# A scan kernel with a mixture of experts behind it: expert choice on logits, small layer norm terms on ScalarE, earlier gating, and eight more scatters inside the scan

## What was changed

- Experts are chosen by the two largest logits, not probabilities. `shift` and `share` on VectorE are gone; ScalarE takes the exponentials later, tile by tile, with their sums, and `weigh` makes the two weights.
- `minus` and `less`, small layer norm terms of the early chunks, move from VectorE to ScalarE.
- `spots` has four operations in place of seven.
- Gating tasks stand closer together; the count and the list of group 1 move from behind the scan into it, with 8 of the 24 scatters of group 1. The interval between scatters in the scan goes from 27/8 to 8/3 units. After the scan, group 2's steps stand one or two pairs earlier, and VectorE reads answers from pair 20 on, not 22.
- Buffers of the attention stage are padded so that each begins on a line of 128 bytes; in the fused stage the large buffers are allocated first.

```diff
@@ -79,6 +80,17 @@
 
     def sb(self, name, shape, dt=F32):
         return self.ctx.enter_context(self.nc.sbuf_tensor(f"{self.prefix}_{name}", shape, dt))
+
+    def line(self, name, shape, dt=F32):
+
+        size = 2 if dt == BF16 else 4
+        for n in shape[1:]:
+            size *= n
+        tensor = self.sb(name, shape, dt)
+        size += -size % ROOM
+        if size % LINE:
+            self.sb(f"{name}_end", [P, (LINE - size % LINE) // 4])
+        return tensor
 
     def psum(self, name, shape, dt=F32):
...
-        far = [sp.sb(f"far{s}", [P, 3, WIN], BF16) for s in range(2)]
+        stage = [sp.line(f"stage_{n}", [P, S]) for n in "qk"]
+        qs = [sp.line(f"qs{s}", [P, S], F32R) for s in range(3)]
...
@@ -830,7 +842,22 @@
 
     with nc.cleanup_on_exit(), ExitStack() as ctx:
         sp = Space(nc, ctx, "ffn")
+        begin = sp.sb("begin", [P, 24])
+        hi = sp.sb("hi", [P, 2, KT, CH], F32R)
...
@@ -1627,7 +1640,7 @@
 GROUP_FIRST = (0, 8, 20)
 PAIR_FIRST = (0, 18, 40)
 PAIRS_ALL = sum(GROUP_LIST) // 2
-BY_SCALAR = 22
+BY_SCALAR = 20
 MAXT, MAXL = max(GROUP_TILES), max(GROUP_LIST)
 
 
@@ -1675,22 +1688,28 @@
 
 
 
-TURNED_BACK_AT = (1, 3, 26, 28, 52)
-TURNED_AT = (15, 19, 41, 45, 65)
-HIDDEN_AT = (17, 21, 43, 47, 67)
+TURNED_BACK_AT = (1, 3, 22, 24, 44)
+TURNED_AT = (12, 16, 34, 38, 53)
+HIDDEN_AT = (14, 18, 36, 40, 55)
 LOGIT_CHUNKS = ((0, 1), (2, 3), (4,), (5, 6, 7))
-LOGITS_AT = (24, 50, 70)
-
-SQUARED_AT = (6, 8, 31, 33, 57)
+LOGITS_AT = (20, 42, 57)
+COUNTED_AT = (27, 63)
+
+SQUARED_AT = (4, 6, 26, 28, 47)
 SPREAD_CHUNKS = ((0, 1), (2, 3), (4,))
-SPREAD_AT = (10, 35, 59)
-NORMALISED_AT = (13, 15, 39, 41, 62)
+SPREAD_AT = (8, 30, 49)
+NORMALISED_AT = (10, 12, 32, 34, 51)
 
 LATE_BACK_AT = (2, 4, 6)
-LATE_TURNED_AT = (8, 10, 12)
-LATE_HIDDEN_AT = (9, 11, 13)
-LATE_SPREAD_AT = (5, 7, 9)
-LATE_LOGITS_AT = 15
+LATE_TURNED_AT = (7, 9, 11)
+LATE_HIDDEN_AT = (8, 10, 12)
+LATE_SPREAD_AT = (5, 7, 8)
+
+WHOLE = float(2 ** 23)
+LATE_LOGITS_AT = 14
+
+EARLY_SCATTERS = 8
+SCATTERED_AT = [31 + 8 * n // 3 for n in range(2 * GROUP_TILES[0] + EARLY_SCATTERS)]
 
 
 def ahead(g):
...
+        total_exp, minus_top = mx.sb("total_exp", [P, MAXT]), mx.sb("minus_top", [P, MAXT])
         top = mx.sb("top", [P, NT, 8])
         topi, topf = mx.sb("topi", [P, MAXT, 8], U32), mx.sb("topf", [P, MAXT, 2])
         mine = mx.sb("mine", [P, 2, MAXT, E2])
         both = mx.sb("both", [P, MAXT + 1, E2], BF16)
-        number, rounds = mx.sb("number", [P, E2], I32), mx.sb("rounds", [P, E2])
-        upto, before = mx.sb("upto", [P, E2]), mx.sb("before", [P, E2])
+        rounds = mx.sb("rounds", [P, E2])
+        upto = mx.sb("upto", [P, 1 + E2])
         work = mx.sb("work", [P, MAXL * E2])
         place_f = mx.sb("place_f", [P, 2, MAXT])
         place = [mx.sb(f"place{h}", [P, 2, GROUP_TILES[h]], U32) for h in range(NG3)]
...
@@ -2075,10 +2095,9 @@
                 for q in range(len(LOGITS_AT)):
                     if ahead(g) == LOGITS_AT[q]:
                         logits(q)
-                if ahead(g) == 36:
-                    count(0)
-                if ahead(g) == 94:
-                    count(1)
+                for grp in range(2):
+                    if ahead(g) == COUNTED_AT[grp]:
+                        count(grp)
             turn_rows(0)
...
@@ -2170,10 +2189,14 @@
 
             def square(c, s):
 
+                if s == 0:
+                    tiles = slice(TPC * c, TPC * (c + 1))
+                    eng.wait_ge(z_copied, 2 * c + 2)
+                    nc.scalar.activation(minus[:, tiles], sums[:, tiles], ACT.Copy, scale=-1.0 / D).then_inc(minus_ready, 1)
                 eng.wait_ge(minus_ready, c + 1)
                 for n in (2 * (2 * c + s), 2 * (2 * c + s) + 1):
                     after(eng, squared, n - 1)
-                    nc.scalar.activation(junk[:, n % 2 * D:(n % 2 + 1) * D], x3[:, n], ACT.Square, bias=minus[:, n:n + 1],
+                    nc.scalar.activation(hTs[:, c % 2, n % 2 * D:(n % 2 + 1) * D], x3[:, n], ACT.Square, bias=minus[:, n:n + 1],
                                          accum_out=squares[:, n:n + 1]).then_inc(squared, 1)
...
             def normalise(c, s):
-                eng.wait_ge(less_ready, 1 + [c in chunks for chunks in SPREAD_CHUNKS].index(True))
+                eng.wait_ge(rstd_ready, 1 + [c in chunks for chunks in SPREAD_CHUNKS].index(True))
+                for n in (2 * (2 * c + s), 2 * (2 * c + s) + 1):
+                    ins = nc.scalar.activation(less[:, n:n + 1], minus[:, n:n + 1], ACT.Copy, scale=rstd[:, n:n + 1])
+                ins.then_inc(less_ready, 1)
+                eng.wait_ge(less_ready, 2 * c + s + 1)
                 for n in (2 * (2 * c + s), 2 * (2 * c + s) + 1):
                     ins = nc.scalar.activation(x3[:, n], x3[:, n], ACT.Identity, bias=less[:, n:n + 1], scale=rstd[:, n:n + 1])
...
-            def exponent(h):
-                eng.wait_ge(shifted, h + 1)
-                p = pr[h % 2][:, 0:GROUP_TILES[h]]
-                nc.scalar.activation(p, p, ACT.Exp).then_inc(exp_ready, 1)
+            def exponents(h):
+
+                tiles, first = GROUP_TILES[h], GROUP_FIRST[h]
+                eng.wait_ge(top_ready, h + 1)
+                nc.scalar.activation(minus_top[:, 0:tiles], top[:, first:first + tiles, 0], ACT.Copy, scale=-1.0).then_inc(minus_top_ready, 1)
+                eng.wait_ge(minus_top_ready, h + 1)
+                nc.scalar.activation(top[:, first:first + tiles, 2], top[:, first:first + tiles, 2], ACT.Exp)
+                for n in range(tiles):
+                    ins = nc.scalar.activation(pr[h % 2][:, n], pr[h % 2][:, n], ACT.Exp, bias=minus_top[:, n:n + 1], accum_out=total_exp[:, n:n + 1])
+                ins.then_inc(exp_ready, 1)
 
             def read_rows(p):
                 eng.wait_ge(turned, p + 1)
...
@@ -2371,15 +2404,20 @@
                 add(g)
                 for n in range(GROUP_TILES[0]):
                     for k in range(2):
-                        if ahead(g) == 40 + 27 * (2 * n + k) // 8:
+                        if ahead(g) == SCATTERED_AT[2 * n + k]:
                             scatter(0, n, k)
+                for n in range(GROUP_TILES[1]):
+                    for k in range(2):
+                        if 2 * n + k < EARLY_SCATTERS and ahead(g) == SCATTERED_AT[2 * GROUP_TILES[0] + 2 * n + k]:
+                            scatter(1, n, k)
             for n in range(GROUP_TILES[1]):
                 for k in range(2):
-                    after(eng, rowsT_ready, 1 + 13 * (2 * n + k) // (2 * GROUP_TILES[1]))
-                    scatter(1, n, k)
+                    if 2 * n + k >= EARLY_SCATTERS:
+                        after(eng, rowsT_ready, 1 + 11 * (2 * n + k - EARLY_SCATTERS) // (2 * GROUP_TILES[1] - EARLY_SCATTERS))
+                        scatter(1, n, k)
             for n in range(GROUP_TILES[2]):
                 for k in range(2):
-                    after(eng, rowsT_ready, 21 + 14 * (2 * n + k) // (2 * GROUP_TILES[2]))
+                    after(eng, rowsT_ready, 19 + 14 * (2 * n + k) // (2 * GROUP_TILES[2]))
                     scatter(2, n, k)
             gather(0, 35, 10)
...
 
-            def less_sum(c):
-
-                tiles = slice(TPC * c, TPC * (c + 1))
-                eng.wait_ge(z_copied, 2 * c + 2)
-                nc.vector.tensor_scalar(minus[:, tiles], sums[:, tiles], -1.0 / D, None, ALU.mult).then_inc(minus_ready, 1)
-
             def inverse_early(q):
                 tiles = slice(TPC * SPREAD_CHUNKS[q][0], TPC * (SPREAD_CHUNKS[q][-1] + 1))
                 eng.wait_ge(std_ready, q + 1)
-                step(nc.vector.reciprocal(rstd[:, tiles], std[:, tiles]))
-                nc.vector.tensor_tensor(less[:, tiles], minus[:, tiles], rstd[:, tiles], ALU.mult).then_inc(less_ready, 1)
+                nc.vector.reciprocal(rstd[:, tiles], std[:, tiles]).then_inc(rstd_ready, 1)
 
             def moments(c):
                 after(eng, var_ready, c - HELD)
...
                 eng.wait_ge(lg_ready, q + 1)
+                if h == 2:
+                    eng.wait_ge(exp_ready, 1)
                 nc.vector.tensor_tensor(pr[h % 2][:, n:n + tiles], spare[:, 0:tiles * E2].rearrange("p (n e) -> p n e", e=E2), along(b2[:], tiles),
                                         ALU.add).then_inc(lg_read, 1)
-
-            def shift(h):
-                tiles = GROUP_TILES[h]
-                p = pr[h % 2][:, 0:tiles]
-                eng.wait_ge(lg_read, len(LOGIT_CHUNKS) - len(GROUP_TILES) + h + 1 if h > 0 else 1)
-                step(nc.vector.tensor_reduce(red[:, 0:tiles], p, AX, ALU.max))
-                nc.vector.tensor_tensor(p, p, over(red[:, 0:tiles], tiles), ALU.subtract).then_inc(shifted, 1)
-
-            def share(h):
-                tiles = GROUP_TILES[h]
-                p = pr[h % 2][:, 0:tiles]
-                eng.wait_ge(exp_ready, h + 1)
-                step(nc.vector.tensor_reduce(red[:, 0:tiles], p, AX, ALU.add))
```

(174 more changed lines are left out.)

11 lines of the change are left out of this document (removed).

## The computation

```python
# scan (L1_attn): dt, Bt, Ct are projections of u
A_bar = jnp.exp(dt[..., None] * A)
B_bar = (A_bar - 1.0) / A * Bt
x_in = B_bar * u[..., None]
def step(h, inp):
    a_t, x_t, c_t = inp
    h = a_t * h + x_t
    return (h, jnp.sum(c_t * h, axis=-1))
_, ys = jax.lax.scan(step, h0, xs)
y = jnp.moveaxis(ys, 0, 1) + D_skip * u
...
# mixture of experts (L1_ffn): xf is the normalised u + y
h = jax.nn.gelu(xf @ wg1 + bg1, approximate=False)
logits = (h @ wg2 + bg2)[:, :E]
probs = jax.nn.softmax(logits, axis=-1)
top_vals, top_idx = jax.lax.top_k(probs, K)
gates = jnp.zeros((N, E), xf.dtype).at[jnp.arange(N)[:, None], top_idx].set(top_vals)
def body(y, eb):
    We_e, be_e, g_e = eb
    return (y + g_e[:, None] * (xf @ We_e + be_e), None)
y, _ = jax.lax.scan(body, y0, (We, be, gates.T))
```

## Baseline

| | before |
|---|---|
| median of 3 runs | 2602.61 us (2598.61 to 2603.9) |
| profiled execution | 2609.33 us, span 2607.2 us |
| PE busy | 2448.7 us (94%) |
| DVE busy | 1933.1 us (74%) |
| ACT busy | 1434.4 us (55%) |
| POOL busy | 1110.5 us (43%) |
| mean granted TensorE clock | 0.976 |

### Profiler output for the unedited kernel

The page is one execution under the profiler, slowest core; times in us unless marked ns, Lnnn a source line. Parts: engine busy times, 40 slices in busy tenths (PEclk is TensorE's granted clock), DMA queues, the critical chain, the costliest instruction groups (busy, mean ns, idle before and its releaser), DMA issues. The chain is left out here.

```text
span 2607.2 us, 43116 instructions
## 1 busy us (share of the span) xinstructions
PE 2448.7 (94%) x15059; PEld 1546.6 (59%) x15059; DVE 1933.1 (74%) x3974; ACT 1434.4 (55%) x2608; POOL 1110.5 (43%) x1092
## 2 busy tenths in 40 slices
PE   8999999999999999989999997999999999998882
PEld 4433333333333333367777775888888777886762
DVE  3777777777777776165766665999999989895256
ACT  3466666666666666544444454656666676654220
POOL 3522222222222222101000001899999887896354
PEclk9999999999999999999999998999999999999996
DMA  8533333333333331200000000111111131225685
GB/s 250 166 71 69 72 80 61 59 59 59 59 59 59 59 59 59 85 25 17 17 17 17 17 26 29 49 61 61 57 53 61 67 114 62 71 75 167 209 257 163
DMA packets 117583, 200.53 MB, mean 77 GB/s; under 512 B 16900, under 2 KB 75320, under 8 KB 114168
## 3 DMA queue, kind: packets, MB, share of 16 engines
q1 hardware_dynamic: 107000, 176.80, 25.5%
q0 software_dynamic: 6144, 16.79, 2.0%
q10 hardware_dynamic: 4224, 4.19, 0.5%
HBM read 114.44 MB, written 78.79 MB: 74 GB/s over the span
## 5 line engine op out<-in xcount | busy, mean ns | idle before, releaser
L644 ACT ACTIVATE ssm_in_dt<-att_s 128x512 f32<-128x512 f32 (+3 forms) x1280 | 610.1, 535 | 348.2 <-PE att_s L541 183.5
L733 DVE TENSOR_REDUCE att_partmax<-att_s 128x1 f32<-128x512 f32 x768 | 494.1, 686 | 112.7 <-PE att_s L515 66.3
L541 PE MATMUL att_s<-att_qs,att_ks 49*128 49x512 f32 (+3 forms) x1280 | 435.4, 420 | 16.1 <-ACT ssm_in_dt L644 13.8
L515 PE MATMUL att_s<-att_ks,att_qs 49*128 49x512 f32 (+3 forms) x1280 | 435.7, 425 | 4.0 <-DVE att_qs L723 4.0
L541 PEld LDWEIGHTS att_s<-att_qs,att_ks 49*128 49x128 f32 x1280 | 207.8, 185 | 380.5 <-ACT ssm_in_dt L644 307.5
L1957 PE MATMUL ssm_ps<-ssm_hi,ssm_halves 128*128 128x512 f32 x1024 | 407.2, 398 | 14.0 <-DVE ssm_lo L2402 7.1
L1958 PE MATMUL ssm_ps<-ssm_lo,ssm_halves 128*128 128x512 f32 x1024 | 401.2, 392 | 0.0
L1959 PE MATMUL ssm_ps<-ssm_hi,ssm_halves 128*128 128x512 f32 x1024 | 401.2, 392 | 0.0
L432 POOL TENSOR_SCALAR_AFFINE_SELECT ssm_in_dt<-ssm_in_dt 128x256 f32<-128x256 f32 x256 | 104.0, 406 | 620.5 <-ACT ssm_in_dt L644 561.6
L2335 POOL TENSOR_TENSOR ssm_cc<-ssm_cc,ssm_h 128x512 f32<-128x512 f32 x256 | 332.5, 1299 | 74.9 <-DVE ssm_h L2431 64.0
L584 PE MATMUL att_o_ps<-ssm_in_dt,att_vst 128*32 128x512 f32 (+3 forms) x2560 | 340.7, 542 | 5.3 <-ACT ssm_in_dt L644 5.3
(11 more groups left out here) (331 smaller groups left out, 3693.2 us busy)
## 6 DMA issues: line engine op xcount, KB each, us to landing
qk_halves<-ssm_in_dt SPq DMA_DIRECT2D x64, 256.0 KB, 2.9
scan_halves<-ssm_halves SPq DMA_DIRECT2D x32, 512.0 KB, 2.9
ssm_halves<-scan_halves SPq DMA_DIRECT2D x32, 512.0 KB, 3.4
moe_sorted<-att_hidden SPq DMA_DIRECT2D x31, 512.0 KB, 9.8
moe_answers<-ssm_cc SPq DMA_DIRECT2D x62, 256.0 KB
att_far<-bias_tables SPq DMA_DIRECT2D x96, 136.0 KB, 8.7
att_stage_q<-qk_halves SPq DMA_DIRECT2D x96, 128.0 KB, 4.3
att_stage_k<-qk_halves SPq DMA_DIRECT2D x96, 128.0 KB, 5.9
```

The source lines that it names most:

```text
L515: mm = nc.tensor.matmul(s1[:, S1_BANK[at], 0:hi - lo], qs[p % 3][half(b, ROWS), I * P:(I + 1) * P], ks[p % 3][half(b, ROWS), lo:hi], start ...
L541: mm = nc.tensor.matmul(s2[:, turn % RING, 0:hi - lo], ks[p % 3][half(b, ROWS), J * P:(J + 1) * P], qs[p % 3][half(b, ROWS), lo:hi], start ...
L644: nc.scalar.activation(prob[:, b, step % 2, x * CH + lo:(x + 1) * CH], s2[:, turn % RING, 0:CH - lo], ACT.Exp, scale=1.0 / HD).then_inc(s2 ...
L733: nc.vector.tensor_reduce(most, piece, AX, ALU.max).then_inc(s1_read, 1)
```

## Measured

About level: a run takes 0.5% more time than it did.

The changed kernel takes 2618.89 us (median of 10 runs, 2614.73 to 2621.7) against 2605.8 us for the kernel before beside it (10 runs): a ratio of 1.005 with a 95% interval of 1.0038 to 1.0061. It is slower by about 13 us. The profiled execution took 2620.54 us, its span is 2618.8 us.

What follows compares the result with a forecast made beforehand. The prediction took VectorE, TensorE and GpSimd as nearly full in the late scan, with TensorE idling behind it. Gains of 3 (scan) + 8 + 2 (idle time behind) = 13 us off 2602.6 gave 2590 us, between 2576 and 2601.

Steps and rivals of the forecast that it cites:

- The step that failed first: Late scan: eight more GpSimd scatters, near 10 us, about fill its slack over 60 units; scan ends 2 to 4 us earlier.
- a saving of some 20 us: Late scan, 96 units: small operations taken off VectorE, estimated at some 20 us, which the scan can't give back.
- The row of 2.57 us for a small product: Late scan: profile row of one small VectorE operation taking 2.57 us, cited for the operations the change takes off VectorE.
- the 3 us which the forecast took from the scan: Late scan: ends only some 2 to 4 us earlier, entered in the sum as 3 us.
- 10 us were to come back: Expert stage behind the scan: TensorE idle time recovered, about 8 us in the second idle stretch plus 2 in the first.
- the forecast 6 to 10: Behind the scan: group 2's scatters, the first waiting until 2438.66, come 6 to 10 us earlier, in a less dense burst.
- The way to lose: Late scan: GpSimd becomes the limit, eight scatters lengthen it by 10 us, about 2609 us; chance of slower 0.08.

## Looking back

### Why the prediction was wrong

The forecast was 2590 us with a range to 2601; the kernel takes 2618.89 us, 0.5% slower than before and not 0.5% faster.

**The main cause** is group 1's work inside the scan: its choice and list on VectorE, packed into units 59 to 67 (weights at 70), together with eight more scatters on GpSimd. With both put back where they stood, at the end of the scan and behind it, and the rest of the change kept, the kernel took 2604.11 us: 14.8 us less. Either half can be defused and most of the loss goes: with the scatters alone put back it took 2606.28 us, with the list steps spread over units 61 to 88 and the scatters kept it took 2604.75 us. The scatters need the list, so they can't be tried without it. The list inside the scan without the scatters takes 7.2 us (packed) or 8.1 us (spread) of the stage from the first of the 96 scans to GpSimd's last add, and 2.2 or about 6 us of the kernel. The scatters on top add 10.1 us to the stage when the steps are packed and 3.3 us when they are spread. (The interval of group 0's scatters went with these eight from 27/8 to 8/3 units and is in these numbers.)

**How it costs.** That stage grew from 301.76 to 320.42 us: 8.27 us are GpSimd's scatters, 10.39 us are time in which GpSimd waits, mostly for scans. VectorE's small list operations take 2.67 us in place of 0.18, or 3.73 in place of 1.08, while GpSimd's multiplies and adds run; VectorE falls behind, TensorE stops up to 2.70 us at a time since it may be only two units ahead, and the following scans come late. With the eight scatters out the same two operations took 0.18 and 1.24 us, and VectorE was busy 5.5 us less in the stage (277.69 to 272.18). So the scatters charge VectorE as well as GpSimd. Behind the scan GpSimd still has adds to do (it ends 13.53 us after the last scan's begin, not 5.87) and TensorE waits 6.07 us for one of them.

**The step that failed first** was that eight more scatters, near 10 us, are about what GpSimd's slack leaves, so that the scan ends 2 to 4 us earlier. The scatters were sized well (8.27 us measured). The room for them was not: the last scan began 9.3 us later than before, not 2 to 4 us earlier, and GpSimd's last add came 17.0 us later. Its idle time was 40 us in the 302 us of the stage before, and 29.5 us of that ended with a scan of VectorE, so it depended on VectorE, which the scatters also slow. Taken out alone, they gave back 10.06 us of the stage, 7.44 of them GpSimd's own work: none of it had been absorbed. That isn't a law of the idle time: with the list steps spread, GpSimd's waits shrank by 5.67 us when the scatters were put in, and the 8.96 us of work lengthened the stage by only 3.29.

**The second failure** was to book VectorE's side of the change as a saving of some 20 us. The list of group 1 came into the scan, its choice moved in it from units 77 to 91 to units 43 to 60, and the sum had no term for the list. VectorE's busy time in the stage went from 277.42 to 277.69 us; with group 1's steps put back it was 269.94. The row of 2.57 us for a small product showed the price that such operations have there; it was read as a reason to expect much from removing them, and not as the price of those that move in. The saving was too large as well: with group 1 and the gating schedule as before, VectorE has 9.06 us less work, not 20. The stage is then 3.75 us shorter and the kernel takes 2596.29 us, 0.3% faster than before. That this is close to the 3 us which the forecast took from the scan is partly luck: the forecast had them for a kernel with the scatters inside, and this kernel also keeps the padded buffers and the earlier steps behind the scan.

**A term that was missing** is the closer gating schedule of chunks 0 to 4. It takes the kernel from 2596.29 to 2604.11 us. The scan of unit 20 begins 66.0 us after that of unit 0, with the old schedule 59.0 us; part of that is work that merely stands earlier. At unit 58 the difference is 5.2 us, and the stage as a whole is 5.15 us longer. The trace of the changed kernel shows a candidate for a part of it, a copy of ScalarE that waited for the DMA of the expert biases, and TensorE behind it:

```profile
2100.28 0.58 ACT L2231 COPY ssm_raw<-ssm_ps 128x512 f32<-128x512 f32 x1 [2.54 <-DMA moe_be_pad<-ssm_raw]
```
```profile
2100.92 0.66 PE L2014 MATMUL ssm_ps<-moe_ident,ssm_out_z 128*128 128x128 f32 x4 [2.70 <-ACT ssm_raw L2231]
```

The wait is there with group 1 outside too (2.71 us) and gone with the old schedule; it wasn't tried by itself.

**Behind the scan** 10 us were to come back. From GpSimd's last add to the end 5.4 us did (239.5 to 234.1, single traces). Group 2's first scatter stands 6.7 us nearer to that add, within the forecast 6 to 10, but counted from an add that comes 17 us later. The queue waits remained: 6.67 us at 2477 where one of 8.40 was, 7.08 us at 2393, in a burst of scatters, loads and stores, and 3.03 us on sorted rows where it was 4.89.

**The way to lose** that was named, GpSimd becoming the limit with 2609 us, had the right engine and direction. It fell 9.9 us short. About 3 us of these are the base (the kernel before took 2605.8 us in ten runs, 2602.6 in the three that the forecast started from). It had no term for the list on VectorE and none for the closer gating schedule, each of which the runs show to cost several us.

**What stays open.** With the list steps spread, the scatters inside the scan don't cost but gain about 4.7 us (0.9997 against 1.0015 of the kernel before), though the stage is 3.29 us longer with them. The gain stands behind the stage, where TensorE's longest wait was 3.48 and not 10.31 us. What sets that wait isn't settled: it was 8.50 us in the changed kernel with 16 scatters left there, and 4.29 to 10.31 us in the five kernels with 24. So how much of the 14 us that the spreading brought lies in group 1's steps, and how much in how that wait happened to fall, is open too. The padded buffers weren't tried by themselves: they are in the kernel that is faster than before, so they aren't the 13 us.

### What to carry to other kernels

Before moving small work of VectorE beside a stage in which GpSimd runs elementwise operations back to back, look up what the same operation takes there and what it takes elsewhere in the trace; here it was 0.18 against 2.67 us for one, while a reduction (0.65 us) and an operation on a PSUM input (0.17 us) kept their time. An engine's idle share is not room by itself: ask what ended the idle time, and whether the new work slows that. When a change moves work onto two coupled engines, try each part alone and look at the stage as well as the total: here the list alone took 7 to 8 us of the stage, and the scatters 10 us more beside packed steps but 3 us beside spread ones.

### What the runs showed of the hardware

A VectorE operation that runs beside GpSimd's elementwise operations may wait for more than the GpSimd operation in progress. In the kernel with spread steps, one of 1.08 us took 4.99 us, and three operations of GpSimd (1.29, 1.28 and 1.28 us) began after it had started. With group 1 put back, a cast of 128x24 elements, which takes 0.31 us where nothing delays it, took 5.24 us:

```profile
2342.80 5.24 DVE L2584 CAST moe_topf<-moe_topi 128x24 f32<-128x24 uint32 x1
```
```profile
2343.00 1.28 POOL L2369 TENSOR_TENSOR ssm_cc<-ssm_cc,ssm_h 128x512 f32<-128x512 f32 x1
2344.24 1.27 POOL L2378 TENSOR_TENSOR ssm_out_z<-ssm_out_z,ssm_cc 128x512 f32<-128x512 f32 x1
2345.48 1.29 POOL L2369 TENSOR_TENSOR ssm_cc<-ssm_cc,ssm_h 128x512 f32<-128x512 f32 x1
2346.74 1.27 POOL L2378 TENSOR_TENSOR ssm_out_z<-ssm_out_z,ssm_cc 128x512 f32<-128x512 f32 x1
2350.27 1.27 POOL L2369 TENSOR_TENSOR ssm_cc<-ssm_cc,ssm_h 128x512 f32<-128x512 f32 x1 [2.26 <-DVE ssm_h L2470]
```

Four operations of GpSimd began after it, and it ended at 2348.04, as the last of them did (2348.01) and GpSimd had to wait for a scan. The first case ended as GpSimd turned to a scatter. The Trainium skill, page "SBUF — State Buffer", section "Who interferes with whom", has whichever engine issues first keep the pair "for the whole instruction", which would bound the wait by one operation of about 1.3 us; the measurements are three and four times that, so here they decide. It isn't always so: in the kernel with the scatters alone outside, the large comparison took 1.24 us beside GpSimd, and an add of GpSimd took 2.12 in place of 1.28 us.

That a GpSimd with a backlog makes each such VectorE operation dearer fits these rows and the scatters and the packed list costing so much more together. It is argued, not shown: no run here varies the backlog alone, and with the steps spread VectorE's busy time was high with the scatters (280.04 us) and without (278.86).
